# One set of eight PSUM banks, four row tiles for narrow scores, and the causal mask on VectorE

## What was changed

One pool of eight banks takes the place of three pools, and each word of ORDER now names its bank or banks after a slash; the order of the steps and the engine of many copies are new as well. Scores of "self" and "cross" fill four units in one step, on four 32-row tiles in four banks, and "cross" with 512 columns in one product instead of two of 256. The causal mask is added by VectorE while it moves the scores from PSUM to SBUF; the maximum is taken from SBUF and the exponential works in place there. Each bin of the mlp has a row tile of its own, and all bins of a team are loaded at the team's last "wo" of cross. The gate-and-up weights are loaded from ScalarE's queue instead of SyncE's, and the results are stored from SyncE's queue instead of GpSimd's.

```diff
 ORDER = """
-mem:00 mem:10 mem:20 scores.fuse:00 scores.fuse:20 soft.fuse:00 scores.fuse:10 kv.one:10s soft.fuse:10 turn.fuse:00v
...
+turn.self:03s/2 scores.self:10/7451 soft.self:10 values.self:00/3 ff1.one:21/6 ff1.one:20/0 soft.self:11 soft.self:13
...
-        products, scores, attended = psum_pool("products", 3), psum_pool("scores", 3), psum_pool("attended", 2)
+        psum = psum_pool("psum", 8)
+        products = scores = attended = psum
+        def units_at_once(block):
+            return UNITS if block in ("self", "cross") else 2
...
-    def plan(self, key):
-        b = self.n % len(self.banks)
+    def plan(self, b, key):
         self.of[key] = (b, self.uses[b])
         self.uses[b] += 1
-        self.n += 1
...
-        bin_x = [sb(f"bin_x{m}", [P, D]) for m in bins]
+        bin_x = [sb(f"bin_x{n}", [P, D]) for n in range(len(BINS))]
...
# SyncE
-                if kind == "rows":
-                    g, j = BINS[q]
-                    m = q % BUFFERS
-                    if q >= BUFFERS:
-                        sp.wait_ge(s_rows_out[q - BUFFERS], 16)
-                    for p in TEAMS[g]:
+                if key in last_cross:
+                    team = TEAM[q]
+                    for p in TEAMS[team]:
                         sp.wait_ge(s_scattered[p], 16)
-                    sp.dma_start(bin_x[m][:], rows_in[g][j * P:(j + 1) * P, :]).then_inc(s_rows[m], 16)
-                if kind == "gu" and i == 2 and q + 2 < len(BINS):
-                    products.wait_full(sp, key)
-                    load_expert_gu(q + 2, expert_of(q + 2))
+                    for n, (g, j) in enumerate(BINS):
+                        if g == team:
+                            sp.dma_start(bin_x[n][:], rows_in[g][j * P:(j + 1) * P, :]).then_inc(s_rows[n], 16)
...
+                if kind == "ff2" and block == "three":
+                    products.wait_emptied(sp, key)
+                    s = slot(block, q)
+                    sp.dma_start(out[q], x[s][:]).then_inc(s_stored[s], 16)
...
# GpSimd
-                if kind == "ff2" and block == "three":
-                    products.wait_emptied(pool, (kind, block, q, 0))
-                    pool.dma_start(out[q], x[s][:]).then_inc(s_stored[s], 16)
...
# TensorE
-                    pair = [(block, q, 2 * i + e) for e in range(2)]
+                    many = units_at_once(block)
+                    pair = [(block, q, many * i + e) for e in range(many)]
...
                     elif block == "self":
-                        for e in range(2):
-                            mm(banks[e][:], ident_bf[:], causal[:].unsqueeze(1).to_broadcast([P, GROUP, P]), start=True, stop=False)
                         for c in range(DC):
-                            for e in range(2):
-                                rows = slice(32 * (2 * i + e), 32 * (2 * i + e) + 32)
+                            for e in range(many):
+                                rows = slice(32 * e, 32 * e + 32)
                                 last[e] = mm(banks[e][:, c * 256:(c + 1) * 256], queries[s][rows, c * P:(c + 1) * P],
-                                             keys[s][rows, c * 256:(c + 1) * 256], start=False, stop=(c == DC - 1))
+                                             keys[s][rows, c * 256:(c + 1) * 256], start=True, stop=True)
                     else:
-                        for c in range(2):
-                            for e in range(2):
-                                rows = slice(32 * (2 * i + e), 32 * (2 * i + e) + 32)
-                                last[e] = mm(banks[e][:, c * 256:(c + 1) * 256], queries[s][rows, 0:P],
-                                             keys[s][rows, c * 256:(c + 1) * 256], start=True, stop=True)
+                        for e in range(many):
+                            rows = slice(32 * e, 32 * e + 32)
+                            last[e] = mm(banks[e][:], queries[s][rows, 0:P], keys[s][rows, 0:512], start=True, stop=True)
...
# ScalarE
+                    if block == "self":
+                        b, h, unit = block_no[block, q], GROUP * i, probs[n % RING]
+                        for j in range(GROUP):
+                            last = nc.scalar.activation(unit[:, j, :], unit[:, j, :], ACT.Exp, bias=minus_max[:, b, h + j:h + j + 1],
+                                                        accum_out=total[:, b, h + j:h + j + 1])
+                        last.then_inc(s_causal, 1)
+                        continue
...
+                    if i == 2 and q + 2 < len(BINS):
...
+                        act.dma_start(expert_gu[q % 2][:].rearrange("p c n -> p (c n)"),
+                                      a["expert_gu"][e].rearrange("o p n -> (o p) n")).then_inc(s_expert_gu[q % 2], 16)
...
# VectorE
+                    if block == "self":
+                        before = turn_before(key)
+                        if before is not None:
+                            attended.wait_full(dve, before)
+                        unit = probs[unit_no[key] % RING]
+                        scores.empty(nc.vector.tensor_tensor(unit[:], scores.bank(key)[:].rearrange("p (g n) -> p g n", g=GROUP),
+                                                             causal[:].unsqueeze(1).to_broadcast([P, GROUP, P]), ALU.add), key)
+                        scores.wait_emptied(dve, key)
+                        nc.vector.tensor_reduce(minus_max[:, b, h:h + g], unit[:], AX.X, ALU.max, negate=True).then_inc(s_max, 1)
+                        continue
```

More of the change, by code:

```diff
@@ L68 @@
[L68 to L121, removed]
-gu.mlp:11 rows.mlp:30 turn.one:70v turn.one:73v nT.one_ff:60s gu.mlp:20 turn.one:72s ff1.one:61 values.one:70v
@@ L123 @@
-values.one:71v ff1.one:60 gu.mlp:21 ff2.one:60 xn.self:60 gu.mlp:22 wo.one:70 xn.one_ff:70 nT.self:60s gu.mlp:12
-qkv.self:60 nT.one_ff:70v down.mlp:20 qkT.self:60s ff1.one:71 qkT.self:61 ff1.one:70 scores.self:60 soft.self:60
-xn.mlp:30 soft.self:61 ff2.one:70 down.mlp:10 turn.self:61s xn.self:70 nT.mlp:30s scores.self:61 soft.self:62
-nT.self:70v gu.mlp:30 rows.mlp:40 qkv.self:70 gu.mlp:31 gu.mlp:32 qkT.self:71 soft.self:63 qkv.self:71 rows.mlp:50
-xn.mlp:40 turn.self:62v inv.self:60 qkT.self:70s down.mlp:30 xn.mlp:50 turn.self:60v scores.self:70 nT.mlp:50s
@@ L168 @@
-wo.three:60 xn.three_ff:60 ff2.three:50 nT.three_ff:60s ff1.three:71 ff1.three:60 ff1.three:61 ff2.three:70
-ff2.three:60
+mem:00/0 mem:10/1 mem:20/2 scores.fuse:00/3 soft.fuse:00 scores.fuse:20/4 scores.fuse:10/5 kv.one:00v/6
+turn.fuse:00s/7 kv.one:02s/0 soft.fuse:10 values.fuse:00/1 kv.one:12s/2 kv.one:22s/3 turn.fuse:10s/7 mcT:00/6
+kv.one:03s/0 rope:00/5 values.fuse:10/1 soft.fuse:20 gate:00/2 turn.fuse:20s/3 mcT:10/7 kv.one:10s/6 values.fuse:20/5
+xn.fuse:00 gate:10/0 xn.one:00 mcT:20/1 kv.one:23s/4 xn.fuse:10 kv.one:13s/2 gate:20/3 xn.one:10 kv.one:20s/7
@@ new lines @@
+nT.one:00s/6 kv.one:11s/5 kv.one:01s/0 q.one:00s/1 nT.one:10s/4 q.one:01s/2 plan:00/3 scores.one:00/76 soft.one:01
+xn.fuse:20 scores.one:01/50 q.one:10s/1 soft.one:03 soft.one:02 xn.one:20 inv.one:01 q.one:11v/4 inv.one:03
+nT.one:20s/2 inv.one:02 scores.one:10/36 scores.one:11/10 soft.one:00 turn.one:01s/4 soft.one:13 inv.one:00
+turn.one:03v/5 soft.one:10 q.one:20v/2 inv.one:13 turn.one:02s/7 q.one:21s/4 turn.one:00s/5 values.one:01s/0
+soft.one:11 values.one:00v/2 scores.one:20/37 inv.one:10 soft.one:12 inv.one:11 inv.one:12 wo.one:00/4 turn.one:12v/5
@@ new lines @@
+turn.one:11s/0 xn.one_ff:00 turn.one:13s/2 turn.one:10s/6 scores.one:21/14 soft.one:20 nT.one_ff:00v/0 soft.one:21
+values.one:11s/5 values.one:10v/2 soft.one:23 inv.one:20 soft.one:22 inv.one:22 ff1.one:00/6 wo.one:10/0 xn.one_ff:10
+ff1.one:01/3 turn.one:22v/2 kv.one:21v/7 nT.one_ff:10s/5 ff2.one:00/4 inv.one:23 ff1.one:10/1 ff1.one:11/6 xn.self:00
+inv.one:21 turn.one:20v/0 nT.self:00s/3 turn.one:23v/2 ff2.one:10/7 xn.self:10 qkv.self:00/5 qkv.self:01/4
+nT.self:10s/1 turn.one:21v/6 qkT.self:01/0 qkT.self:00s/3 values.one:21s/2 values.one:20v/7 scores.self:00/5416
@@ new lines @@
+soft.self:01 soft.self:00 soft.self:02 qkv.self:10/3 soft.self:03 wo.one:20/0 qkT.self:11/2 inv.self:00 xn.one_ff:20
+turn.self:01s/7 qkT.self:10s/4 turn.self:00s/5 qkv.self:11/1 rT.self:00v/3 turn.self:02s/6 nT.one_ff:20v/0
+turn.self:03s/2 scores.self:10/7451 soft.self:10 values.self:00/3 ff1.one:21/6 ff1.one:20/0 soft.self:11 soft.self:13
+soft.self:12 wo.self:00/2 xn.cross:00 ff2.one:20/7 ckv.cross:00/3 inv.self:10 nT.cross:00s/4 xn.self:20
+turn.self:11s/1 turn.self:13s/6 turn.self:12v/5 cq.cross:00s/0 turn.self:10s/2 ckv.cross:10/4 scores.cross:00/7136
@@ new lines @@
+nT.self:20s/0 soft.cross:01 soft.cross:00 rT.self:10v/2 values.self:10/5 soft.cross:03 soft.cross:02 qkv.self:20/4
+wo.self:10/0 turn.cross:02s/2 turn.cross:01s/5 qkT.self:21/1 inv.cross:00 qkT.self:20s/7 turn.cross:00s/6
+ckv.cross:01/4 xn.cross:10 turn.cross:03s/3 ckv.cross:11/2 scores.self:20/5706 rT.cross:00s/1 nT.cross:10s/3
```

(95 more changed lines are left out.)

132 lines of the change are left out of this document (56 added, 76 removed).

## What the kernel has to compute

```
fuse : x = rmsnorm(x + sigmoid(W [x, ctx]) * ctx),  ctx = attention(x, memory)
one  : x += tanh(g) * Wo attention(LN(x), context, key mask);  x += tanh(g) * W2 gelu(W1 LN(x))
self : s = q k^T / 4;  s = where(row >= column, s, -max)
       x += dense(softmax(s) v)          # q, k, v, dense by the row's expert, two experts
cross: x += Wd (softmax(q k^T / sqrt(8)) v)            # keys and values from the context
mlp  : x += down(silu(gate(n)) * up(n)),  n = rmsnorm(x)   # by the row's expert
three: as one, with weights of its own
```

## Where the time went without the edit

| what | value |
|---|---|
| median of 3 runs (lowest, highest) | 706.47 us (703.43, 706.92) |
| the profiled execution, its span | 706.64 us, 704.9 us |
| PE busy, share of the span | 683.2 us, 97% |
| PE weight load busy | 572.3 us, 81% |
| DVE busy | 383.0 us, 54% |
| ACT busy | 396.2 us, 56% |
| POOL busy | 130.4 us, 18% |
| the chain that ended last: PE, DMA, DVE | 82%, 7%, 5% |
| a reduction over a unit's scores on DVE, mean | 658 ns |

### One profiled run, no edit

The page is one execution under the profiler, slowest core; times in us unless marked ns, Lnnn a source line. Parts: engine busy times, 40 slices in busy tenths (PEclk is TensorE's granted clock), DMA queues, the critical chain, the costliest instruction groups (busy, mean ns, idle before and its releaser), DMA issues.

```text
span 704.9 us, 14470 instructions
## 1 busy us (share of the span) xinstructions
PE 683.2 (97%) x5452; PEld 572.3 (81%) x5452; DVE 383.0 (54%) x1000; ACT 396.2 (56%) x1411; POOL 130.4 (18%) x176
## 2 busy tenths in 40 slices
PE   8999999999999999999699998999999999999996
PEld 5788868678897867779598876878989988998886
DVE  1685566786655457776353445765454353634420
ACT  4465547676665485777363445565756545444741
POOL 3132200011332100011220000023222212323310
PEclk9999999999999999999899999999999999999999
DMA  8950000000000000001432741521330100000000
GB/s 296 411 211 1 1 1 8 9 24 24 10 2 0 1 2 15 25 9 23 144 119 96 290 163 51 211 85 36 122 111 16 61 16 23 2 15 18 1 1 23
DMA packets 15429, 47.19 MB, mean 67 GB/s; under 512 B 2049, under 2 KB 10241, under 8 KB 12801
## 3 DMA queue, kind: packets, MB, share of 16 engines
q1 hardware_dynamic: 13056, 42.23, 16.6%
q0 software_dynamic: 1152, 3.15, 1.3%
q10 hardware_dynamic: 1152, 0.88, 0.4%
HBM read 41.54 MB, written 4.72 MB: 66 GB/s over the span
## 4 chain that ended last, share of the span: by engine, by line
PE 82%; DMA 7%; DVE 5%; issue 2%; ACT 1%; SPq 1%; POOL 1%; DVEq 0%; POOLq 0%
PE products L949 18%; PE products L886 14%; PE attended L784 7%; PE products L960 6%; PE products L899 6%; PE attended L807 4%; PE scores L749 3%; PE products L969 3%; PE products L861 3%; DMA bin_x<-rows_in 2%; PE products L864 2%; PE scores L767 2%; PE scores L759 2%; PE products L874 2%; PE attended L815 2%
## 5 line engine op out<-in xcount | busy, mean ns | idle before, releaser
L1016 ACT ACTIVATE probs<-scores,minus_max 128x128 f32<-128x128 f32 x520 | 183.6, 377 | 97.2 <-DVE minus_max L1160 96.4
L1016 ACT ACTIVATION_READ_ACCUMULATOR probs<-scores,minus_max 128x1 f32 x520 | 111.8, 215 | 0.0
L1160 DVE TENSOR_REDUCE minus_max<-scores 128x4 f32<-128x512 f32 (+1 forms) x136 | 87.3, 658 | 44.2 <-PE scores L749 15.9
L659 POOL TENSOR_TENSOR rstd<-var_eps,minus_half 128x1 f32<-128x1 f32 x66 | 37.1, 562 | 381.5 <-DVE var_eps L1082 381.5
L666 POOL TENSOR_TENSOR probs<-probs,inv_total 128x512 f32<-128x512 f32 x64 | 66.6, 1043 | 111.0 <-DVE inv_total L1167 110.3
L784 PE MATMUL attended<-table,probs 128*128 128x128 f32 x520 | 75.9, 275 | 0.6 <-POOL probs L666 0.6
L784 PEld LDWEIGHTS attended<-table,probs 128*128 128x128 f32 x520 | 60.7, 141 | 13.8 <-issue 10.6
L886 PE MATMUL products<-xnT,w_q 128*128 128x128 f32 x512 | 64.4, 281 | 6.6 <-DVE xnT L478 6.2
L886 PEld LDWEIGHTS products<-xnT,w_q 128*128 128x128 f32 x512 | 61.5, 196 | 10.0 <-issue 9.4
L475 ACT ACTIVATE probsT<-attended 128x512 f32<-128x512 f32 (+1 forms) x79 | 45.5, 597 | 32.0 <-PE attended L784 31.6
L886 PE MATMUL products<-xnT,w_ff 128*128 128x128 f32 x512 | 61.4, 276 | 0.1
(11 more groups left out here) (185 smaller groups left out, 1079.3 us busy)
## 6 DMA issues: line engine op xcount, KB each, us to landing
expert_gu<-in_expert_gu SPq DMA_DIRECT2D x10, 1408.0 KB, 7.1
expert_down<-in_expert_down SPq DMA_DIRECT2D x10, 768.0 KB, 4.5
w_ff<-in_one SPq DMA_DIRECT2D x2, 1024.0 KB, 15.1
w_ff<-in_three SPq DMA_DIRECT2D x2, 1024.0 KB, 4.9
bin_x<-rows_in SPq DMA_DIRECT2D x10, 128.0 KB, 2.6
rows_out<-bin_x SPq DMA_DIRECT2D x10, 128.0 KB, 4.4
w_kv<-in_one_kv SPq DMA_DIRECT2D x1, 1024.0 KB, 7.9
w_q<-in_one_q SPq DMA_DIRECT2D x1, 1024.0 KB, 11.1
```

The source lines that it names most:

```text
L659: nc.gpsimd.tensor_tensor(rstd[:, n:n + 1], var_eps[:, n:n + 1], minus_half[:], ALU.pow).then_inc(s_rstd, 1)
L1016: last = nc.scalar.activation(probs[n % RING][:, j, :], scores.bank(key)[:, j * P:(j + 1) * P], ACT.Exp, bias=minus_max[:, b, h + j:h + j ...
L1160: nc.vector.tensor_reduce(minus_max[:, b, h:h + g], scores.bank(key)[:, 0:g * P].rearrange("p (h k) -> p h k", h=g), AX.X, ALU.max, negate ...
```

## Forecast, written ahead of the run

TensorE was taken to bound the kernel where the change acts. The terms were summed as 706.5 - 28 - 3 + 2 = 673.5 us; with sharing by four row tiles unseen, the forecast was 677 us, range 665 to 692.

## Measured

Change in run time: -5.7%.

The kernel after took 666.47 us (median of 4 runs, 664.52 to 666.8) against 706.69 us for the kernel before (703.43 to 707.96): a ratio of 0.9432, 95% interval 0.9395 to 0.9468, or 40.2 us less. The profiled execution of after spans 662.7 us.

The account below looks back on a forecast made before the run.

Parts of the forecast that it names:

- the unseen sharing: Narrow scores: four row tiles assumed to share as well as the values' column tiles; unseen in the rows, so 677 us forecast.
- the terms for the tiles and the mask: TensorE work removed: 18.6 us from narrow scores on four row tiles, 9.5 us from the "self" mask; 28 us in sum.
- that for the rows: Bins' rows loaded at a team's last scatter: credited 3 us, for TensorE's idle time and lower clock from 320 to 360 us.
- a sharing of 3.3: Narrow values on four column tiles: 34 ns against 113 ns full price; applied to scores, 18.1 to about 8.8 us per block.
- the longer way from scores to probabilities and the claim of four banks at once: Scores: one more VectorE step in the chain and four banks free at once; 2 us of new waits charged.
- the rival of a wait in each of 32 units: Scores: longer chain and four-bank claims make TensorE wait about 1.2 us per unit, 38 us, ending at 714 us; slower 0.05.
- The result's store: End of the kernel: the store moves to a hardware queue, worth under 1 us.

## Review

### Why the prediction was right, and where its sizes were off

The prediction was 677 us, within 665 to 692; the time was 666.5. Its direction and its main reason held: TensorE, busy 97% of the span before, sets the time, and the change took work from it. Its sum is added up wrongly: 706.5 - 28 - 3 + 2 is 677.5 us and not 673.5, so the 677 us hold none of the caution for the unseen sharing that they were meant to hold. And that the time lies in the range, 1.5 us above its lower end, is in part luck: the terms for the tiles and the mask were 2.7 and 3.9 us too large, and that for the rows 6.3 us too small.

**The main cause.** The narrow scores, four row tiles in one step instead of two, are the largest part. A step costs 1.06 us with two tiles and 1.08 us with four, and there are 16 steps instead of 32. With the four tiles forced apart into two pairs again, by one small product over the whole array between them, the kernel after took 682.4 us instead of 666.5. The prediction put 18.6 us on this, from a sharing of 3.3 that the values' four column tiles show; the group times fell by 17.9 us (18.1 + 18.1 to 9.2 + 9.1), and the time by 15.9, which holds 1.8 us of the 16 small products. The Trainium skill gives in "TensorE: Matmul & The Clock Gate", section "Measured speedup vs the span model", a measured speedup of 3.07 for four row tiles of 32 rows with 512 columns. The trace of the kernel after shows somewhat more: 64 records of 512 columns in 9.1 us are 142 ns each, where an undivided fp32 record of 512 columns costs 15.4 us / 32 = 481 ns, 3.4 times as much:

```profile
L907 PE MATMUL psum<-w_v_qkv,xnT 128*128 128x512 f32 x32 | 15.4, 602 | 0.0
```

**The mask.** The prediction took the group's 9.5 us whole. Put back on TensorE it cost 5.6 us by the medians, and 6.6 us between the two profiled executions. The group's time counts each step's tail, which the next step overlaps; from start to start a mask takes 0.24 us, 32 of them 7.7 us. So this term was too large by 3 to 4 us, of which the overlap explains 1.8.

**The rows: the step that failed.** The prediction credited 3 us for loading all rows at the team's last scatter, with the 6.2 us of idle time from 320 to 360 us before its eyes. They are worth 9 to 11 us: loaded at each bin's own step again in the kernel after they cost 9.3 us, and loaded early in the kernel before they gave 11.5. Two things were missed. There was a second such stretch, from 420 to 430 us, with 2.8 us idle and the clock at 0.83. And the half clock behind a wait costs as well. In the chain of the kernel before, 16 records of the queries' products took 3.58 us right after the 6.2 us gap, and the next such group 1.79 us at the full clock:

```profile
344.37 3.58 PE products L886 x16
...
348.61 1.79 PE products L886 x16
```

Behind the second gap two groups of four records of 256 columns took 1.79 and 1.91 us, and 1.03 us each at the full clock (TensorE's timelines of the kernel before):

```profile
131.80 1.03 PE L899 MATMUL products<-w_v_qkv,xnT 128*128 128x256 f32 x4
...
426.03 1.79 PE L899 MATMUL products<-w_v_qkv,xnT 128*128 128x256 f32 x4
427.61 1.91 PE L899 MATMUL products<-w_l_qkv,xnT 128*128 128x256 f32 x4
```

Idle time of 9.0 us, 1.8 us for the first group and 1.6 us for the other two are 12.4 us, all from rows of the trace before; 11.5 of them came back when the rows alone were loaded early.

**New waits.** The prediction charged 2 us for the longer way from scores to probabilities and the claim of four banks at once. None appears at the scores: TensorE's idle time is 13.5 us, with the additions on VectorE and with the mask back on TensorE alike. VectorE's additions (18.8 us) fit in its own idle time; the rival of a wait in each of 32 units, 1.2 us each, does not show. One wait that the prediction did not look for is there, in the last part: TensorE stands idle for 2.8 us, from 505 us on, as long as in the second of the two stretches of the kernel before. From the waits and from the chain of the kernel after:

```profile
PE psum L882 <- DVE heads L1124: 2.8, 1, 2.8
...
495.86 3.48 DMA out<-x
500.14 4.43 DMA x<-rows_out,row_of
```

A sequence's rows are gathered into the buffer of an earlier sequence, after that one's result is stored. Whether the new order or the store's new queue made this wait was not run.

**The result's store.** It was put at under 1 us, without a row for it. From the last addition to the end of the span it is 2.3 us instead of 4.9, 2.6 us less.

**The sum.** 15.9 us for the tiles, 5.6 for the mask and 9.3 for the rows, each measured by undoing it alone, make 30.8 us. With all three undone together the kernel took 700.75 us, 34.3 us more than after and 3.9 less than the kernel before beside it (704.63); these 3.9 us are order, banks and queues together, with the 2.6 us of the store among them. The sum of 34.3 and 3.9 is 38.2 us and not 40.2, since the kernel before took 704.63 us in the thirteen executions beside these runs and 706.69 us in the four beside the result. The 3.5 us between 30.8 and 34.3 are what the parts cost more together than alone, within the spread of that kernel (696.5 us at a mean granted clock of 1.000, 706.7 us at 0.985). The banks in one set, the most visible part of the change, are thus at most a small part of the gain by themselves; but four units at once did not fit the three banks that the scores had before.

### What to carry to other kernels

Where TensorE sets the time, count the steps of small products and not their columns alone: a step over four row tiles costs what one over two costs, so bring all four into the same step. A small load for which an in-order engine waits does not belong behind a large one on a queue that itself waits in the order; issue it when its data exist, into a tile of its own. When a wait leaves TensorE idle for some microseconds, read the granted clock of the next window too, since the wait may cost more than its length.
